# Both attention weights in one transfer, and TensorE kept at work until they are in

## The chip, the cores and the metric

The kernel runs on the 8 cores of one Trainium2 chip. The cores do not talk to each other: each has its own eighth of the batch and its own copy of the weights. The metric is device time in microseconds, the time of the slowest core.

## The reference

One layer of a graph network over 128 graphs of 64 nodes with 384 features, added to its input and normalised.

```
hi  = x @ W1_w[:384] + dep_emb @ W1_w[384:] + W1_b          # per edge, by its type
hj  = x @ W2_w[:384] + dep_emb @ W2_w[384:] + W2_b
rel = sum(hi * hj)                                          # over 384 features, for every pair of nodes
A   = softmax(where(adj, rel, -1e9))
h   = relu((A @ x) @ gcn_w + gcn_b)
out = layernorm(x + h @ Wo_w + Wo_b)
```

For edges of one type only, which is what the inputs have, `rel` between the nodes i and j is x_i M x_j plus a term of i, a term of j and a constant, with M = W1 W2^T (384 x 384) made of the first 384 rows of both weights. With c1 and c2 the constant vectors of the two sides (type embedding times the last 64 rows, plus bias), the vector terms are W1 c2 and W2 c1, and the constant is c1 . c2.

## The kernel before

Each core has 16 graphs, 1024 nodes, in two groups of 512 (`g` = 0, 1), each of four tiles of 128 nodes (`t`). The 384 features are three chunks of 128 (`KC` = 3). The weights and x come transposed where a product wants it so. There is one program for each engine, written out by hand, and semaphores between them; each engine does its list in the order written.

Products that need float32 accuracy are made of three passes at the faster float32r type: each operand is split into a high part, made by a copy that rounds (`w1T_hi`), and a low part, the rest (`w1T_lo`); hi-hi, hi-lo and lo-hi are added up in PSUM. The splits of the front are shared out as follows. ScalarE makes w1T_hi (L380, L383), then the hi parts of x0 (L386), M (L389), gcn_w (L392) and x1 (L395). VectorE makes w2T_hi (L496), w1T_lo (L501, L505), x0's low parts (L510) and M's (L515). GpSimd makes w2T_lo (L330), then gcn_w's low parts (L335), x1's (L340) and wo_w's.

The order of TensorE: five products of a matrix of ones with itself (L770, `WARM_UPS[0]`), whose result nobody reads; the row c1 (L776), which waits for `emb1`, made by VectorE (L484) from `w1e_emb_sb`; one more such product of ones; then M into `m_ps`, chunk by chunk of the summed feature. For the first chunk, e = 0, the order is hi-hi for the three parts of the rows, each as soon as its w1T_hi is there (L784), then lo-hi (L787), then hi-lo (L790). For e = 1 and 2 each part of the rows has its three passes together, when all splits of that chunk are there (L763 to L765, in the helper `product`). Each matmul moves 386 columns: 384 of W2, a column c2 (so that W1 c2 falls out of the same product) and a zero. c2 is computed by VectorE (L488), straight into column 384 of `w2T_sb`.

Behind M come z0 = M x for group 0 (L808 to L813), y0 = x gcn_w for its four tiles (L763 to L765 once more), the relevances of group 0 (L837), z1 and the first tile of y1, the aggregation of group 0 (L857), which needs the softmax of VectorE and ScalarE, and so on for group 1 up to the output products.

SyncE issues all loads, in this order: `w1e_emb` (L277), `w2e_emb` (L278), then for each e a transfer of w2T (L280) and one of w1T (L281), three of x0 (L283), gcn_w (L284), w2n, x1, adj, wo_w, two biases and the rows of x for the residual (L293). A weight transfer has 128 pieces of 1.5 KB, one for each partition.

Of the kernel before, what the change touches and what calls it, by code (L numbers as in the profile page):

```python
# [12 lines left out]
P = 128  # L13
CORES = 8
NEG = -1000000000.0
LN_EPS = 1e-05
WARM_UPS = (5, 1)


def adj_resnorm_kernel(  # L20
# [34 lines left out]
    YW = HID + 2  # L55

    ctx = ExitStack()
    with ctx:
        def sb(name, shape, dt=F32):
            return ctx.enter_context(nc.sbuf_tensor(name, shape, dt))  # L60
# [4 lines left out]
        def sem(name):  # L65
            return ctx.enter_context(nc.semaphore(name))


        w2T_sb = sb("w2T_sb", [P, KC, YW])
        w1T_sb = sb("w1T_sb", [P, KC, HID])  # L70
        w1T_hi = sb("w1T_hi", [P, KC, HID], F32R)
# [6 lines left out]
        emb1 = sb("emb1", [DEP, P])  # L78
# [74 lines left out]
                res[:].rearrange("p t d -> p (t d)"),  # L153
                w1T_sb[:].rearrange("p k d -> p (k d)")))

# [163 lines left out]
        def _(pool):  # L319
# [159 lines left out]
        def _(dve):  # L479
            nc.vector.memset(ones[:], 1.0).then_inc(ones_ready, 1)  # L480
            for padded in (w2T_sb[:], gcn_hi[:].bitcast(F32), gcn_lo[:].bitcast(F32)):
                nc.vector.memset(padded[:, :, HID + 1:YW], 0.0).then_inc(pad_zeroed, 1)
            dve.wait_ge(w1e_emb_in, 16)
            nc.vector.tensor_copy(emb1[:], w1e_emb_sb[:, HID:HID + 1].to_broadcast([DEP, P])).then_inc(emb1_ready, 1)  # L484

            dve.wait_ge(w2e_emb_in, 16)
            for c in range(KC):
                nc.vector.scalar_tensor_tensor(out=products[:, c * DEP:(c + 1) * DEP], in0=w2e_emb_sb[:, c, :], scalar=1.0,  # L488
                                               in1=emb1_row, op0=ALU.mult, op1=ALU.mult,
                                               accum_out=w2T_sb[:, c, HID:HID + 1]).then_inc(c2_ready, 1)  # L490

            dve.wait_ge(c2_ready, KC)
            dve.wait_ge(pad_zeroed, 1)
            for e in range(KC):
                dve.wait_ge(w2_in[e], 16)
                nc.vector.tensor_copy(w2T_hi[:, e, :], w2T_sb[:, e, :]).then_inc(w2_hi_ready, 1)  # L496
                if e == 0:
                    for c in range(KC):
                        o = slice(c * P, (c + 1) * P)
                        dve.wait_ge(w1_hi_ready, c + 1)  # L500
                        nc.vector.tensor_tensor(w1T_lo[:, 0, o], w1T_sb[:, 0, o], w1T_hi[:, 0, o].bitcast(F32),  # L501
                                                ALU.subtract).then_inc(w1_lo_ready, 1)
                else:
                    dve.wait_ge(w1_hi_ready, KC + e)
                    nc.vector.tensor_tensor(w1T_lo[:, e, :], w1T_sb[:, e, :], w1T_hi[:, e, :].bitcast(F32),  # L505
                                            ALU.subtract).then_inc(w1_lo_ready, 1)

# [252 lines left out]
        def _(pe):  # L760
# [19 lines left out]

            pe.wait_ge(w2_hi_ready, 1)
            for c in range(KC):
                pe.wait_ge(w1_hi_ready, c + 1)
                nc.tensor.matmul(m_ps[:, c, :], w1T_hi[:, 0, c * P:(c + 1) * P], w2T_hi[:, 0, :], start=True, stop=False)  # L784
            for c in range(KC):
                pe.wait_ge(w1_lo_ready, c + 1)
                nc.tensor.matmul(m_ps[:, c, :], w1T_lo[:, 0, c * P:(c + 1) * P], w2T_hi[:, 0, :], start=False, stop=False)  # L787
            pe.wait_ge(w2_lo_ready, 1)
            for c in range(KC):
                nc.tensor.matmul(m_ps[:, c, :], w1T_hi[:, 0, c * P:(c + 1) * P], w2T_lo[:, 0, :], start=False, stop=False)  # L790
            for e in range(1, KC):
                pe.wait_ge(w1_lo_ready, KC + e)
# [289 lines left out]
```

## Time and profile before

| | |
|---|---|
| median of 3 runs | 74.13 us (73.86 to 75.53) |
| the profiled execution | 74.12 us, span of its slowest core (core 3) 72.0 us |
| spans of the cores 0 to 7 | 70.4, 71.8, 71.9, 72.0, 71.9, 70.7, 71.6, 71.2 us |
| mean granted clock, cores 0 to 7 | 0.949, 0.937, 0.938, 0.929, 0.947, 0.966, 0.951, 0.968 |
| busy on core 3 | TensorE 62.0 us (86%), VectorE 40.8 (57%), ScalarE 30.1 (42%), GpSimd 29.6 (41%) |
| moved by the DMA queues of core 3 | 8.47 MB |
| chain that ended last, by engine | TensorE 60%, VectorE 12%, DMA 6%, ScalarE 5%, issue 4%, GpSimd 3% |

The profiled execution lies 2.1 us over the span of its slowest core, and at the median of the runs. Times in a timeline are microseconds from the span's start; a line stands for one instruction or several merged ones, and the start of the next line shows what one really took, since the duration of a matmul holds its tail, in which the next one already runs. The share of the span that an engine is busy says little on which engine ends a stage; the waits and the starts do.

### The profile page before, as it was taken

To read this page: it belongs to the slowest core of one execution; us is meant where nothing else is said; L and a number is where in the kernel's file an instruction comes from. 1 tells how busy PE (TensorE), PEld (TensorE's weight loads), DVE (VectorE), ACT (ScalarE), POOL (GpSimd) and SP (SyncE) were. 2 spreads that over 40 slices of the span, in tenths; PEclk is the share of its full clock that TensorE was granted. 3 is DMA by queue.
4 is the path that set the end of the run, shared out by engine and by line. 5 is a ranking of instruction groups with operands and counts; after the bars stand their busy time and mean duration, and the time that the engine had idled before them with its cause. 6 is when DMAs were issued, how large, how long until landed. Compare 5 with 4: busy or idle time off the path is not lost.

```text
span 72.0 us, 1125 instructions; the slowest of 8 cores (70.4 to 72.0 us)
## 1 busy us (share of the span) xinstructions
PE 62.0 (86%) x391; PEld 56.7 (79%) x391; DVE 40.8 (57%) x115; ACT 30.1 (42%) x65; POOL 29.6 (41%) x41
## 2 busy tenths in 40 slices
PE   4991999999999999999998999999999999990000
PEld 4941989978889997988887999989999999990000
DVE  1142343999851700798398086039797696998500
ACT  5203116973079622202924576220803379347000
POOL 5305532009539999999900000000006380176400
PEclk9999999999988888888999999999999999999755
DMA  0898999999999510000000000000000000723650
GB/s 4 181 184 230 263 306 351 318 333 308 338 373 289 186 79 41 0 5 0 0 0 0 9 0 0 0 0 0 5 0 0 9 0 0 259 78 141 219 189 11
DMA packets 4102, 8.47 MB, mean 118 GB/s; under 512 B 573, under 2 KB 2942, under 8 KB 4094
## 3 DMA queue, kind: packets, MB, share of 16 engines
q1 hardware_dynamic: 4094, 8.36, 37.3%
q8 instruction: 5, 0.08, 0.5%
q14 instruction: 3, 0.02, 0.2%
HBM read 6.79 MB, written 1.57 MB: 116 GB/s over the span
## 4 chain that ended last, share of the span: by engine, by line
PE 60%; DVE 12%; DMA 6%; ACT 5%; issue 4%; POOL 3%; SPq 2%; POOLq 0%; DVEq 0%
PE row_ps L763 11%; PE row_ps L764 11%; PE row_ps L765 10%; PE col_ps L857 8%; DMA w1T_sb<-in_w21T_dram 6%; DVE attnT L574 3%; PE col_ps L808 3%; PE col_ps L813 3%; PE col_ps L809 3%; PE att_ps L837 2%; ACT expd L411 2%; ACT normed L436 2%; POOL rstd L356 2%; PE row_ps L784 2%; DVE row_kept L583 2%
## 5 line engine op out<-in xcount | busy, mean ns | idle before, releaser
L356 POOL TENSOR_TENSOR rstd<-var_eps,minus_half 128x1 f32<-128x1 f32 x8 | 4.6, 583 | 23.7 <-DVE var_eps L640 23.7
L763 PE MATMUL row_ps<-gcn_hi,xT_hi 128*128 128x386 f32 x24 | 8.7, 361 | 0.0
L764 PE MATMUL row_ps<-gcn_lo,xT_hi 128*128 128x386 f32 x24 | 8.5, 354 | 0.0
L765 PE MATMUL row_ps<-gcn_hi,xT_lo 128*128 128x386 f32 x24 | 8.5, 354 | 0.0
L349 POOL TENSOR_TENSOR xb<-xb,wo_b_sb 128x384 f32<-128x384 f32 x8 | 8.3, 1075 | 0.0
L406 ACT ACTIVATE y_sb<-row_ps 128x386 f32<-128x386 f32 x8 | 4.0, 495 | 6.5 <-PE row_ps L765 6.5
L857 PEld LDWEIGHTS col_ps<-attnT,y_sb 128*128 128x128 f32 x48 | 5.6, 192 | 0.5 <-DVE attnT L574 0.5
L857 PE MATMUL col_ps<-attnT,y_sb 128*128 128x128 f32 x48 | 5.8, 277 | 0.2 <-DVE attnT L574 0.2
L411 ACT ACTIVATE expd<-masked,neg_max 128x64 f32<-128x64 f32 x8 | 2.7, 338 | 7.2 <-DVE neg_max L553 7.2
L427 ACT ACTIVATE h_sb<-col_ps,gcn_b_sb 128x512 f32<-128x512 f32 x6 | 4.1, 689 | 3.6 <-PE col_ps L857 3.6
L625 DVE TENSOR_TENSOR res<-row_ps,xb 128x384 f32<-128x384 f32 x8 | 4.4, 554 | 1.9 <-PE row_ps L765 1.1
L330 POOL TENSOR_TENSOR w2T_lo<-w2T_sb,w2T_hi 128x386 fp32r<-128x386 f32 x3 | 3.0, 1005 | 5.8 <-DVE w2T_hi L496 5.8
L580 DVE TENSOR_SCALAR row_term<-y_sb,c1c 128x4 f32<-128x4 f32 x2 | 0.8, 387 | 7.8 <-ACT y_sb L406 7.8
L340 POOL TENSOR_TENSOR xT_lo<-xT_sb,xT_hi 128x512 fp32r<-128x512 f32 x3 | 4.3, 1453 | 2.0 <-ACT xT_hi L395 2.0
L436 ACT ACTIVATE normed<-res,shift,rstd 128x384 f32<-128x384 f32 x6 | 4.0, 702 | 2.5 <-POOL shift L361 2.5
L763 PEld LDWEIGHTS row_ps<-gcn_hi,xT_hi 128*128 128x128 f32 x24 | 4.9, 204 | 0.1
L764 PEld LDWEIGHTS row_ps<-gcn_lo,xT_hi 128*128 128x128 f32 x24 | 4.9, 204 | 0.1
L765 PEld LDWEIGHTS row_ps<-gcn_hi,xT_lo 128*128 128x128 f32 x24 | 4.9, 203 | 0.0
L335 POOL TENSOR_TENSOR gcn_lo<-gcn_sb,gcn_hi 128x384 fp32r<-128x384 f32 x3 | 2.8, 962 | 5.0 <-ACT gcn_hi L392 5.0
L630 DVE BATCH_NORM_STATS2 stats<-res 128x6 f32<-128x384 f32 x8 | 4.5, 561 | 0.0
L598 DVE TENSOR_TENSOR h_lo<-h_sb,h_hi 128x512 fp32r<-128x512 f32 x6 | 4.2, 693 | 0.6 <-ACT h_hi L431 0.5
L401 ACT ACTIVATE z_sb<-col_ps,w2c 128x512 f32<-128x512 f32 x6 | 3.8, 681 | 1.4 <-PE col_ps L765 1.4
(109 smaller groups left out, 157.5 us busy)
## 6 DMA issues: line engine op xcount, KB each, us to landing
xb<-in_xn_dram SPq DMA_DIRECT2D x2, 768.0 KB, 16.2
out_dram<-normed SPq DMA_DIRECT2D x8, 192.0 KB, 2.0
xT_sb<-in_xT_dram SPq DMA_DIRECT2D x3, 256.0 KB, 7.7
xT_sb<-in_xT_dram SPq DMA_DIRECT2D x1, 768.0 KB, 11.8
w2T_sb<-in_w21T_dram SPq DMA_DIRECT2D x3, 192.0 KB, 4.8
w1T_sb<-in_w21T_dram SPq DMA_DIRECT2D x3, 192.0 KB, 5.6
gcn_sb<-in_gcn_w_dram SPq DMA_DIRECT2D x1, 576.0 KB, 9.6
normed<-in_w2n_dram SPq DMA_DIRECT2D x1, 576.0 KB, 9.9
```

Source lines behind the costliest of these rows:

```text
L340: nc.gpsimd.tensor_tensor(xT_lo[1][:, c, :], xT_sb[1][:, c, :], xT_hi[1][:, c, :].bitcast(F32), ALU.subtract).then_inc(x_lo_ready[1], 1)
L349: nc.gpsimd.tensor_tensor(xb[g][:, t, :], xb[g][:, t, :], wo_b_sb[:], ALU.add).then_inc(xb_ready, 1)
L356: nc.gpsimd.tensor_tensor(rstd[:, t:t + 1], var_eps[:, t:t + 1], minus_half[:, t:t + 1], ALU.pow).then_inc(rstd_ready, 1)
L411: nc.scalar.activation(expd[:, t, :], masked[:, t, :], ACT.Exp, bias=neg_max[:, t:t + 1], accum_out=exp_sum[:, t:t + 1]).then_inc(exp_done, 1)
L436: nc.scalar.activation(normed[g][:, t, :], res[:, t, :], ACT.Identity, bias=shift[:, t:t + 1], scale=rstd[:, t:t + 1]).then_inc(norm_done, 1)
L598: nc.vector.tensor_tensor(h_lo[g][:, c, :], h_sb[:, c, :], h_hi[g][:, c, :].bitcast(F32), ALU.subtract).then_inc(h_lo_ready, 1)
L625: nc.vector.tensor_tensor(res[:, t, :], row_ps[:, t, 0:HID], xb[g][:, t, :], ALU.add).then_inc(res_ready, 1)
L630: nc.vector.bn_stats(stats[:, t, :], res[:, t, :]).then_inc(stats_ready, 1)
L763: nc.tensor.matmul(out_ap, hi_l, hi_r, start=first, stop=False)
L764: nc.tensor.matmul(out_ap, hi_l, lo_r, start=False, stop=False)
L765: return nc.tensor.matmul(out_ap, lo_l, hi_r, start=False, stop=last)
L857: mm = nc.tensor.matmul(col_ps[:, c, o], y_sb[g][:, t, c * P:(c + 1) * P], attnT[:, o], start=True, stop=True)
```

## The change

The two weights become two views of one tensor `w21_sb`, 3 x 2 x 384 elements in each partition, which lie in the same order in memory as in `w21T`. One transfer fills it: 128 pieces of 9 KB. It has one semaphore, `w21_in`. `w1e_emb` is now issued by ScalarE, ahead of its table load. VectorE computes c2 into a small tensor `c2_col` of its own, splits it with two small instructions into the last columns of `w2T_hi` and `w2T_lo`, and makes `emb1` between these, behind c2 instead of ahead of it. The splits of W2 have 384 columns, not 386, and that of w1T_hi is one instruction for every chunk, e = 0 too. TensorE has six products of ones instead of one between the row c1 and M, and M runs for every chunk as it did for e = 0, in the order hi-hi, lo-hi, hi-lo over the three parts of the rows. The number of M's matmuls stays 27. The last lines that change are a view for a branch that isn't taken and a scalar operand that moves with c2.

```diff
-WARM_UPS = (5, 1)
+WARM_UPS = (5, 6)
...
-        w2T_sb = sb("w2T_sb", [P, KC, YW])
-        w1T_sb = sb("w1T_sb", [P, KC, HID])
+        w21_sb = sb("w21_sb", [P, KC, 2, HID])
+        w2T_sb, w1T_sb = w21_sb[:, :, 0, :], w21_sb[:, :, 1, :]
+        c2_col = sb("c2_col", [P, KC, 2])
...
-            sp.dma_start(w1e_emb_sb[:], w1e_emb).then_inc(w1e_emb_in, 16)
             sp.dma_start(w2e_emb_sb[:], w2e_emb).then_inc(w2e_emb_in, 16)
-            for e in range(KC):
-                sp.dma_start(w2T_sb[:, e, 0:HID], w21T[:, e, 0, :]).then_inc(w2_in[e], 16)
-                sp.dma_start(w1T_sb[:, e, :], w21T[:, e, 1, :]).then_inc(w1_in[e], 16)
+            sp.dma_start(w21_sb[:].rearrange("p k w d -> p (k w d)"),
+                         w21T.rearrange("p k w d -> p (k w d)")).then_inc(w21_in, 16)
...
+            act.dma_start(w1e_emb_sb[:], w1e_emb).then_inc(w1e_emb_in, 16)
             act.wait_ge(ones_ready, 1)
             nc.scalar.activation(act_warm[:], ones[:, 0:1], ACT.Exp).then_inc(act_warmed, 1)
 
-            act.wait_ge(w1_in[0], 16)
-            for c in range(KC):
-                o = slice(c * P, (c + 1) * P)
-                nc.scalar.activation(w1T_hi[:, 0, o], w1T_sb[:, 0, o], ACT.Identity).then_inc(w1_hi_ready, 1)
-            for e in range(1, KC):
-                act.wait_ge(w1_in[e], 16)
+            act.wait_ge(w21_in, 16)
+            for e in range(KC):
                 nc.scalar.activation(w1T_hi[:, e, :], w1T_sb[:, e, :], ACT.Identity).then_inc(w1_hi_ready, 1)
...
-            dve.wait_ge(w1e_emb_in, 16)
-            nc.vector.tensor_copy(emb1[:], w1e_emb_sb[:, HID:HID + 1].to_broadcast([DEP, P])).then_inc(emb1_ready, 1)
-
             dve.wait_ge(w2e_emb_in, 16)
             for c in range(KC):
                 nc.vector.scalar_tensor_tensor(out=products[:, c * DEP:(c + 1) * DEP], in0=w2e_emb_sb[:, c, :], scalar=1.0,
                                                in1=emb1_row, op0=ALU.mult, op1=ALU.mult,
-                                               accum_out=w2T_sb[:, c, HID:HID + 1]).then_inc(c2_ready, 1)
+                                               accum_out=c2_col[:, c, 0:1]).then_inc(c2_ready, 1)
 
             dve.wait_ge(c2_ready, KC)
             dve.wait_ge(pad_zeroed, 1)
+            nc.vector.tensor_copy(w2T_hi[:, :, HID:YW], c2_col[:]).then_inc(c2_hi_ready, 1)
+            dve.wait_ge(w1e_emb_in, 16)
+            nc.vector.tensor_copy(emb1[:], w1e_emb_sb[:, HID:HID + 1].to_broadcast([DEP, P])).then_inc(emb1_ready, 1)
+            dve.wait_ge(c2_hi_ready, 1)
+            nc.vector.tensor_tensor(w2T_lo[:, :, HID:YW], c2_col[:], w2T_hi[:, :, HID:YW].bitcast(F32),
+                                    ALU.subtract).then_inc(c2_lo_ready, 1)
+            dve.wait_ge(w21_in, 16)
             for e in range(KC):
...
-                nc.vector.tensor_copy(w2T_hi[:, e, :], w2T_sb[:, e, :]).then_inc(w2_hi_ready, 1)
...
+                nc.vector.tensor_copy(w2T_hi[:, e, 0:HID], w2T_sb[:, e, :]).then_inc(w2_hi_ready, 1)
+                dve.wait_ge(w1_hi_ready, e + 1)
+                nc.vector.tensor_tensor(w1T_lo[:, e, :], w1T_sb[:, e, :], w1T_hi[:, e, :].bitcast(F32),
+                                        ALU.subtract).then_inc(w1_lo_ready, 1)
...
+            pe.wait_ge(c2_hi_ready, 1)
+            for e in range(KC):
+                pe.wait_ge(w2_hi_ready, e + 1)
+                pe.wait_ge(w1_hi_ready, e + 1)
+                for c in range(KC):
+                    nc.tensor.matmul(m_ps[:, c, :], w1T_hi[:, e, c * P:(c + 1) * P], w2T_hi[:, e, :], start=(e == 0),
+                                     stop=False)
+                pe.wait_ge(w1_lo_ready, e + 1)
+                for c in range(KC):
+                    nc.tensor.matmul(m_ps[:, c, :], w1T_lo[:, e, c * P:(c + 1) * P], w2T_hi[:, e, :], start=False, stop=False)
+                pe.wait_ge(c2_lo_ready, 1)
                 pe.wait_ge(w2_lo_ready, e + 1)
                 for c in range(KC):
-                    o = slice(c * P, (c + 1) * P)
-                    mm = product(m_ps[:, c, :], w1T_hi[:, e, o], w1T_lo[:, e, o], w2T_hi[:, e, :], w2T_lo[:, e, :],
-                                 False, e == KC - 1)
+                    mm = nc.tensor.matmul(m_ps[:, c, :], w1T_hi[:, e, c * P:(c + 1) * P], w2T_lo[:, e, :], start=False,
+                                          stop=(e == KC - 1))
```

## Rows read from the trace of the kernel before

**Rows 1.** Waits of TensorE, core 3: engine, line, releaser: us in total, times, longest
```profile
PE row_ps L784 <- ACT w1T_hi L380: 1.7, 1, 1.7
...
PE col_ps L857 <- DVE attnT L574: 0.2, 1, 0.2
```

**Rows 2.** Timeline of core 3, the front: start us, us, engine, line, operation, tiles
```profile
0.73 0.45 SPq L277 DMA_DIRECT2D w1e_emb_sb<-in_w1e_emb_dram  x1
...
1.24 0.36 SPq L278 DMA_DIRECT2D w2e_emb_sb<-in_w2e_emb_dram  x1
...
3.56 0.23 DVE L488 SCALAR_TENSOR_TENSOR products<-w2e_emb_sb 128x65 f32<-128x65 f32 x1 [0.47 <-DMA w2e_emb_sb<-in_w2e_emb_dram]
...
4.00 0.43 SPq L281 DMA_DIRECT2D w1T_sb<-in_w21T_dram  x1
4.01 0.08 DVE L488 DVE_READ_ACCUMULATOR products<-w2e_emb_sb 128x1 f32 x1
...
6.48 0.71 ACT L380 ACTIVATE w1T_hi<-w1T_sb 128x128 fp32r<-128x128 f32 x3 [4.25 <-DMA w1T_sb<-in_w21T_dram]
...
11.22 0.53 ACT L383 ACTIVATE w1T_hi<-w1T_sb 128x384 fp32r<-128x384 f32 x1 [2.01 <-DMA w1T_sb<-in_w21T_dram]
```

**Rows 3.** Timeline of core 3, TensorE's matmuls up to z0
```profile
1.05 2.50 PE L770 MATMUL col_ps<-ones 128*128 128x128 f32 x10 [1.05 <-DVE ones L480]
3.34 1.49 PE L776 MATMUL att_ps<-w1e_emb_sb,emb 65*128 65x384 f32 x2
4.62 0.63 PE L770 MATMUL col_ps<-ones 128*128 128x128 f32 x2
6.93 1.30 PE L784 MATMUL row_ps<-w2T_hi,w1T_hi 128*128 128x386 f32 x3 [1.68 <-ACT w1T_hi L380]
...
11.95 0.53 PE L763 MATMUL row_ps<-w2T_hi,w1T_hi 128*128 128x386 f32 x1
...
12.27 0.52 PE L764 MATMUL row_ps<-w2T_lo,w1T_hi 128*128 128x386 f32 x1
...
12.86 0.34 PE L763 MATMUL row_ps<-w2T_hi,w1T_hi 128*128 128x386 f32 x1
...
13.03 0.34 PE L764 MATMUL row_ps<-w2T_lo,w1T_hi 128*128 128x386 f32 x1
...
14.50 0.47 PE L808 MATMUL col_ps<-xT_hi,m_hi 128*128 128x512 f32 x1
```

**Rows 4.** Timeline of core 3, the splits on VectorE and GpSimd
```profile
4.89 0.36 DVE L496 CAST w2T_hi<-w2T_sb 128x386 fp32r<-128x386 f32 x1 [0.80 <-DMA w2T_sb<-in_w21T_dram]
5.34 1.00 POOL L330 TENSOR_TENSOR w2T_lo<-w2T_sb,w2T_hi 128x386 fp32r<-128x386 f32 x1 [2.95 <-DVE w2T_hi L496]
...
9.24 0.56 DVE L505 TENSOR_TENSOR w1T_lo<-w1T_sb,w1T_hi 128x384 fp32r<-128x384 f32 x1 [1.45 <-ACT w1T_hi L383]
```

**Rows 5.** Timeline of core 1, TensorE: first fast matmul of M, and z0
```profile
10.37 0.34 PE L764 MATMUL row_ps<-w2T_lo,w1T_hi 128*128 128x386 f32 x1
...
13.65 0.48 PE L808 MATMUL col_ps<-xT_hi,m_hi 128*128 128x512 f32 x1
```

**Rows 6.** Windows of core 3: busy us of each engine, granted clock, DMA share, GB/s
```profile
4.00:5.00 1.00, 1.00 (x4) 0.66 (x2) 0.20 (x3) 0.00 (x0) 0.00 (x0) 1.00 0.77 149
...
12.00:13.00 1.00, 1.00 (x5) 1.00 (x4) 0.81 (x2) 0.82 (x2) 0.00 (x0) 1.00 1.01 332
...
18.00:20.00 2.00, 2.00 (x9) 1.61 (x9) 1.78 (x9) 0.00 (x0) 0.94 (x1) 0.92 0.99 341
20.00:24.00 4.00, 4.00 (x21) 3.81 (x20) 1.54 (x7) 3.79 (x7) 3.08 (x3) 0.81 0.97 319
...
34.00:36.00 2.00, 2.00 (x10) 1.61 (x9) 0.62 (x2) 2.00 (x10) 2.00 (x3) 0.97 0.00 0
```

**Rows 7.** Timeline of core 3: gcn_w's low parts, and the last tile of y0 copied out
```profile
16.14 2.80 POOL L335 TENSOR_TENSOR gcn_lo<-gcn_sb,gcn_hi 128x384 fp32r<-128x384 f32 x3 [4.97 <-ACT gcn_hi L392]
...
28.66 0.49 ACT L406 ACTIVATE y_sb<-row_ps 128x386 f32<-128x386 f32 x1 [1.29 <-PE row_ps L765]
```

More of the change, by code:

```diff
@@ L153, in adj_resnorm_kernel @@
                 res[:].rearrange("p t d -> p (t d)"),
-                w1T_sb[:].rearrange("p k d -> p (k d)")))
+                w21_sb[:].rearrange("p k w d -> p (k w d)")))
         att_ps = ps("att_ps", [P, TILES, P])
@@ L163, in adj_resnorm_kernel @@
         type_row_ps = att_ps[0:1, 0:2, NODES:P]
-        w1_in, w2_in = ([sem(f"{w}_in{e}") for e in range(KC)] for w in ("w1", "w2"))
+        w21_in = sem("w21_in")
         w1e_emb_in, t_dep_in, w2n_in, gcn_b_in, gcn_in, wo_in, wo_b_in, adj_in = (
@@ L192, in adj_resnorm_kernel @@
         pad_zeroed = sem("pad_zeroed")
+        c2_hi_ready, c2_lo_ready = sem("c2_hi_ready"), sem("c2_lo_ready")
         row_col_ready = sem("row_col_ready")
@@ L329, in _ @@
                 pool.wait_ge(w2_hi_ready, e + 1)
-                nc.gpsimd.tensor_tensor(w2T_lo[:, e, :], w2T_sb[:, e, :], w2T_hi[:, e, :].bitcast(F32),
+                nc.gpsimd.tensor_tensor(w2T_lo[:, e, 0:HID], w2T_sb[:, e, :], w2T_hi[:, e, 0:HID].bitcast(F32),
                                         ALU.subtract).then_inc(w2_lo_ready, 1)
@@ L480, in _ @@
             nc.vector.memset(ones[:], 1.0).then_inc(ones_ready, 1)
-            for padded in (w2T_sb[:], gcn_hi[:].bitcast(F32), gcn_lo[:].bitcast(F32)):
-                nc.vector.memset(padded[:, :, HID + 1:YW], 0.0).then_inc(pad_zeroed, 1)
-            dve.wait_ge(w1e_emb_in, 16)
-            nc.vector.tensor_copy(emb1[:], w1e_emb_sb[:, HID:HID + 1].to_broadcast([DEP, P])).then_inc(emb1_ready, 1)
+            for padded in (c2_col[:, :, 1:2], gcn_hi[:, :, HID + 1:YW].bitcast(F32), gcn_lo[:, :, HID + 1:YW].bitcast(F32)):
+                nc.vector.memset(padded, 0.0).then_inc(pad_zeroed, 1)
             dve.wait_ge(w2e_emb_in, 16)
@@ L489, in _ @@
                                                in1=emb1_row, op0=ALU.mult, op1=ALU.mult,
-                                               accum_out=w2T_sb[:, c, HID:HID + 1]).then_inc(c2_ready, 1)
+                                               accum_out=c2_col[:, c, 0:1]).then_inc(c2_ready, 1)
             dve.wait_ge(c2_ready, KC)
             dve.wait_ge(pad_zeroed, 1)
-            for e in range(KC):
-                dve.wait_ge(w2_in[e], 16)
-                nc.vector.tensor_copy(w2T_hi[:, e, :], w2T_sb[:, e, :]).then_inc(w2_hi_ready, 1)
-                if e == 0:
-                    for c in range(KC):
-                        o = slice(c * P, (c + 1) * P)
[L500 to L506, printed above, removed]
+            nc.vector.tensor_copy(w2T_hi[:, :, HID:YW], c2_col[:]).then_inc(c2_hi_ready, 1)
[5 more added lines that the diff above has]
+            dve.wait_ge(w21_in, 16)
+            for e in range(KC):
+                nc.vector.tensor_copy(w2T_hi[:, e, 0:HID], w2T_sb[:, e, :]).then_inc(w2_hi_ready, 1)
+                dve.wait_ge(w1_hi_ready, e + 1)
+                nc.vector.tensor_tensor(w1T_lo[:, e, :], w1T_sb[:, e, :], w1T_hi[:, e, :].bitcast(F32),
+                                        ALU.subtract).then_inc(w1_lo_ready, 1)
             for c in range(KC):
@@ L528, in _ @@
                 o = slice(c * P, (c + 1) * P)
-                nc.vector.scalar_tensor_tensor(out=products[:, o], in0=c1_row_ps[:, o], scalar=w2T_sb[:, c, HID:HID + 1],
+                nc.vector.scalar_tensor_tensor(out=products[:, o], in0=c1_row_ps[:, o], scalar=c2_col[:, c, 0:1],
                                                in1=ident[:], op0=ALU.mult, op1=ALU.mult,
@@ L777, in _ @@
             warm_up(WARM_UPS[1])
[L781 to L792, printed above, removed]
+            pe.wait_ge(c2_hi_ready, 1)
[9 more added lines that the diff above has]
+                pe.wait_ge(c2_lo_ready, 1)
                 pe.wait_ge(w2_lo_ready, e + 1)
                 for c in range(KC):
-                    o = slice(c * P, (c + 1) * P)
-                    mm = product(m_ps[:, c, :], w1T_hi[:, e, o], w1T_lo[:, e, o], w2T_hi[:, e, :], w2T_lo[:, e, :],
-                                 False, e == KC - 1)
+                    mm = nc.tensor.matmul(m_ps[:, c, :], w1T_hi[:, e, c * P:(c + 1) * P], w2T_lo[:, e, :], start=False,
+                                          stop=(e == KC - 1))
                     if e == KC - 1:
```

## The prediction

> **What bounds the kernel now.** I read the waits first. Once it has started, TensorE waits twice in the whole span: 1.7 us for the first piece of w1T_hi, and later 0.2 us for the transposed attention weights [rows 1]. So from the first matmul of the weight product (M, written to m_ps) the engine is the chain, and what moves the end of M moves what follows. The timeline of the front shows what M's start hangs on. SyncE issues eight transfers one after the other, from 0.73 us to 4.43 us, ahead of the x chunks. The first w1 chunk is used by ScalarE at 6.48 us, the last at 11.22 us, 7.2 us after its issue at 4.00 [rows 2].
>
> The timeline of TensorE is the second half [rows 3]. The five warm-ups take 1.05 to about 3.34, the c1 row matmul the next 1.28 us (3.34 to 4.62), one warm-up follows and then the engine is idle until 6.93. M's 27 matmuls begin at 6.93, and z0 begins at 14.50. Nothing is waited for in between that would explain 7.5 us. Their spacing does: 0.32 us from 11.95 to 12.27, but 0.17 from 12.86 to 13.03, for the same 386 columns; that is the engine at the 1.2 GHz level and then near the 2.4 GHz level. The granted clock of the profile reads 1.00 in both stretches [rows 6], so the level is read from the spacing. Some 19 of the 27 matmuls ran at the slow level. Core 1 had the change of level at 10.37 and began z0 at 13.65 [rows 5]; core 3 at 12.6 to 12.86. On the eight cores it lies between these two, 10.3 to 12.8 us, which is 3.4 to 5.9 us after the engine took up unbroken work at about 6.9. The 4.2 us of warm-up work before did not bring it on any core, or the idle time after it lost it.
>
> **The change, part by part.** All against the profiled execution of before, span 72.0, time 74.12, which is the median of the three runs (74.13).
>
> 1. Landing of the weights. Six issues become one, w1e_emb goes to ScalarE's queue, so w2e_emb is issued at 0.73 and the weights at about 0.73 + 0.41 = 1.15 instead of 1.65 to 4.43 [rows 2]. Bytes to move until they are in: 1.18 MB of weights and 0.23 MB of the two small ones. With 1.5 KB pieces the queue moved 149 GB/s in 4 to 5 us; when pieces of 4.6 KB and more were under way it moved 332 GB/s in 12 to 13 us and 319 in 20 to 24 [rows 6]. No row shows 9 KB pieces. Bounds: 1.41 MB at 332 GB/s is 4.2 us, at 190 (a mean of the early stage, estimated between its 1 us stretches) 7.4 us. The small transfer shows about 2.3 us from issue to use (1.24 to 3.56 [rows 2]), of which I count 1.3 as the delay to the first byte. From 2.0 the landing is then 6.2 at best and 9.4 at worst. I take 6.8, near the fast bound, since the pieces are nearest to the large ones, with 0.6 for the slowest of the 16 engines. ScalarE's first split now takes a whole chunk, 384 columns, so M could start at 6.8 + 0.55 = 7.4 (VectorE's split takes 0.56 for the like [rows 4]).
>
> 2. The warm-ups. VectorE now does c2 first: w2e_emb is in at 0.73 + 2.3 = 3.05; the three products take 3.56 to 4.09, so 0.53; a 3-element copy and two semaphore steps about 0.2; the copy of emb1, taken like one product, 0.23 [rows 2]. The c1 row matmul so starts at about 4.2, not 3.34, with an idle stretch of some 0.8 us before it. Then 1.28 for it, as before for 384 columns, and a warm-up has 128 of the same type, a third, 0.43 (five took 2.5 us with the tail of the last [rows 3]); six are 2.6: TensorE is free at 8.1. This is later than the weights (7.4), so M starts at 8.1, **1.2 us later than before**. The weights may land up to 0.7 us later than I say at no cost; that is the cover of item 1. If it goes, TensorE stands idle.
>
> 3. The clock. TensorE's unbroken work now begins at 4.2 instead of 6.9. With the same delay of 3.4 to 5.9 us the spacing goes to 0.175 at 7.6 to 10.1. At the middle, 8.9, M has 0.8 us of slow matmuls (2.5 of them) and 24.5 x 0.175 = 4.3 us of fast ones: it ends at 8.1 + 0.8 + 4.3 = 13.2, at the bounds 12.8 and 13.9; z0 starts 0.2 later. Against 14.50 on core 3 this is 1.1 us earlier (0.4 to 1.5), against core 1's 13.65 it is 0.2 (from 0.65 earlier to 0.4 later). The time is that of the slowest core, and core 1 with 71.8 us is nearly as slow as core 3, so I count **0.7 us**, between the two.
>
> 4. The order of the product. Every chunk now waits in the order hi-hi, lo-hi, hi-lo. The need at full speed: three matmuls take 0.53, and w2T_lo comes from GpSimd at 1.0 us a chunk [rows 4], first at 6.8 + 0.36 + 1.1 = 8.3, then 9.3 and 10.3. M asks for them at 9.2, 10.8 and 12.4. VectorE gives w1T_lo at 0.92 a chunk: 7.9, 8.8, 9.8, asked for at 8.6, 10.2, 11.8. Cost nothing; were the landing 8 us, the first hi-lo would wait about 0.3. The hi part's extra column, now of its own copies, is ready near 4 us.
>
> 5. What is behind. SyncE's queue is free 3 us earlier, and x0, gcn_w and the rest come earlier by about 2 to 3 us; none ended a wait of TensorE [rows 1]. gcn_lo was done at 18.94 and y0 did not begin before 20.8; it moves with M, as gcn_hi stands behind m_hi on ScalarE, and it keeps its margin [rows 7]. ScalarE's DMA issue delays its table load by half a us, which then waits for the weights in any case.
>
> 6. The 0.81 stage. From about 19 us the granted clock is 0.81 (0.92 in 18 to 20, 0.81 in 20 to 24 [rows 6]). It lasts some 15 us on core 3 (0.97 again in 34 to 36). TensorE's own work is the chain up to 28.7, when the last tile of y0 is done [rows 7]; afterwards the attention weights of group 0 (VectorE, ScalarE) are about equally long. I count no change here. The Trainium skill, "TensorE: Matmul & The Clock Gate", Part 1, speaks against the change: it says that a die goes to 13/16 some 5 to 20 us after its third core begins dense matmuls. The trace agrees in the level, 0.81. By that rule, dense work that begins earlier brings the stage earlier; the sum by it is the stage rival's, below, instead of 73.4.
>
> Sum: 74.12 - 0.7 = **73.4 us**, 1% below the median of before.
>
> **The rivals.**
>
> Stage rival: the 0.81 stage comes earlier by as much as the fast matmuls do (about 3 us), keeps its length, and so takes in 3 us more of the part where TensorE is the chain, giving up 3 us of the part where it isn't. Price 3 x 0.19 = 0.6 us, time 74.0. For it: the stage began on core 3 about 6 us after its change of level and 8 after core 1's [rows 3, 5, 6], so dense work does precede it. Against it: one onset can't tell whether it follows the work or the start of the program, and nothing says that it keeps its length. It is the mechanism behind which the skill's rule stands.
>
> Early clock rival: the 0.8 us idle stretch at 3.4 doesn't count, the level changes before 8 us, M ends at 12.8 on every core. z0 starts 1.5 us earlier on core 3 and 0.7 on core 1. If the slowest core is one of core 3's kind, as it is in this execution, all 1.5 count: 72.6. Against: before, warm-ups and c1 followed each other with hardly a pause for 4.2 us and changed no core's level.
>
> Slower rival, late landing: the one transfer lands at 8.5 us or later, since no 9 KB piece is known and all eight cores read at once. TensorE then pauses for 1 us or more between warm-ups and M, as it did for 1.7 us before, begins M at the slow level, and M takes the 7.0 us it takes now (6.7 on core 1, 7.5 on core 3). Landing 8.5: M 9.1 to 16.1, 1.7 us later, time 75.8; landing 9.4: 76.8. It decides from about 8.5; between 7.5 and 8.5 the pause is short and the end is 13.7 to 14.5, no change. For it: the last w1 chunk took 7.2 us for 0.2 MB [rows 2]. Against: it stood behind five others, all in small pieces.
>
> No-effect rival: what the warm-ups are for fails even without a pause, the level changes at 10.3 to 12.8 as before: M from 8.1 ends at 13.7 to 15.1, z0 0.3 to 0.8 us later, time 74.6.
>
> **How the numbers follow.** Main case 0.45; stage rival 0.17 (74.0); early clock 0.16 (72.6); late landing 0.10 (75.8 to 76.8); no effect 0.08 (74.6); the rest, 0.04, is spread over both sides. The range takes main case, stage and no-effect rivals and most of the early one: 72.3 to 74.9. A measurement of this kernel can tell about 2% from no change, so faster means below 72.65 and slower above 75.6. Faster: over half of early clock and a tail of the main case, 0.14. Slower: late landing, 0.10. Within 2%: 0.76.
>
> **What would show it.** The first w1T_hi of ScalarE at 6.2 to 7.5 us: landing right. M's first matmul at 8.0 to 8.2 with warm-ups right ahead of it: item 2. Spacing 0.17 by 10.1 at the latest on every core: item 3. z0 at 13.0 to 14.1. TensorE's wait on attnT still near 0.2: the gain was passed on. Onset of 0.81 before 17: stage rival. It is wrong if a wait above 0.5 us stands at M's first matmul, if w2T_lo ends a wait, or if z0 is earlier and the span isn't.

## The result: 3% slower, by the weights that land together

The changed kernel takes 76.43 us (median of 4 runs, 76.07 to 76.79) against 74.04 for the one before; the ratio is 1.031 (95% interval 1.027 to 1.036). A second comparison (e10 against the same runs of before as e9) gave 1.031 again (1.026 to 1.037). All ratios here compare fast executions only, since each kernel has some in which a die or a single core runs longer; of e2 that leaves five of ten, and its profile is of one that is left out, of 75.83 us. The prediction said 73.4 us with a range of 72.3 to 74.9 and a chance of 0.10 for slower.

The profile after is of an execution of 76.59 us, 0.2 over the median, with a span of 74.4 us on core 3. The helper tensors show as `w_sb` (w21_sb) and `c_col` (c2_col), since numbers are left out of names. The first lines to read are those of TensorE on core 3, from the timeline; columns as in [rows 3].

```profile
1.05 2.50 PE L763 MATMUL col_ps<-ones 128*128 128x128 f32 x10 [1.05 <-DVE ones L477]
...
4.90 1.65 PE L769 MATMUL att_ps<-w1e_emb_sb,emb 65*128 65x384 f32 x2 [1.35 <-DVE emb L490]
...
6.34 2.77 PE L763 MATMUL col_ps<-ones 128*128 128x128 f32 x12
...
9.85 1.31 PE L779 MATMUL row_ps<-w2T_hi,w1T_hi 128*128 128x386 f32 x3 [0.74 <-ACT w1T_hi L380]
...
13.20 0.99 PE L779 MATMUL row_ps<-w2T_hi,w1T_hi 128*128 128x386 f32 x3
14.03 0.70 PE L783 MATMUL row_ps<-w2T_hi,w1T_lo 128*128 128x386 f32 x3
...
17.15 0.47 PE L799 MATMUL col_ps<-xT_hi,m_hi 128*128 128x512 f32 x1 [0.33 <-ACT m_hi L386]
```

M starts at 9.85, not at 6.93 [rows 3], and z0 at 17.15, not at 14.50. The six warm-ups are through by 9.1, so that TensorE stands idle again, now for 0.74 us, and still begins M at the slow level. What it waits for is in the next lines, of ScalarE, VectorE and GpSimd on the same core, and in two windows of the granted clock and the DMA rate (columns as in [rows 6]).

```profile
9.18 1.35 ACT L380 ACTIVATE w1T_hi<-w_sb 128x384 fp32r<-128x384 f32 x3 [6.31 <-DMA w_sb<-in_w21T_dram]
...
9.63 1.00 POOL L330 TENSOR_TENSOR w2T_lo<-w_sb,w2T_hi 128x384 fp32r<-128x384 f32 x1 [7.23 <-DVE w2T_hi L496]
9.74 1.31 DVE L498 TENSOR_TENSOR w1T_lo<-w_sb,w1T_hi 128x384 fp32r<-128x384 f32 x1 [0.20 <-ACT w1T_hi L380]
...
11.24 0.54 DVE L498 TENSOR_TENSOR w1T_lo<-w_sb,w1T_hi 128x384 fp32r<-128x384 f32 x1
```

```profile
4.00:6.00 2.00, 1.10 (x2) 0.80 (x3) 0.89 (x9) 0.00 (x0) 0.00 (x0) 1.00 0.86 198
...
20.00:24.00 4.00, 4.00 (x19) 3.33 (x18) 2.63 (x13) 1.27 (x4) 4.00 (x5) 1.00 0.96 370
```

The first split of w1 starts at 9.18 where it started at 6.48 [rows 2]; on the eight cores it is 8.3 to 9.6. The last bytes of the weights do come sooner (9.18 against the 11.22 of [rows 2]), but the first ones come 2.7 us later, and M can begin with the first ones. The clock of 20 to 24 us reads 1.00; the 0.81 stage of [rows 6] isn't there.

Two lines of TensorE's waits: the wait for the transposed attention weights has grown from 0.2 us [rows 1] to 1.0, and M's first matmul still waits, 0.7 us instead of 1.7.

```profile
PE col_ps L848 <- DVE attnT L567: 1.0, 1, 1.0
...
PE row_ps L779 <- ACT w1T_hi L380: 0.7, 1, 0.7
```

### The profile page after: what moved, and what is told of

It is laid out like the page before. It is cut to its first block, busy times and chain, and to the rows that moved or that the text cites. A ratio compares the mean times of both kernels' runs of the same rounds, so it can differ in the third digit from the quotient of the medians.

```text
span 74.4 us, 1141 instructions; the slowest of 8 cores (71.2 to 74.4 us)
## 1 busy us (share of the span) xinstructions
PE 62.2 (84%) x401; PEld 56.3 (76%) x401; DVE 42.5 (57%) x115; ACT 29.5 (40%) x63; POOL 29.5 (40%) x41
## 4 chain that ended last, share of the span: by engine, by line
PE 56%; DVE 14%; DMA 11%; ACT 5%; issue 4%; POOL 3%; SPq 1%; POOLq 0%; DVEq 0%
DMA w_sb<-in_w21T_dram 11%; PE row_ps L756 8%; PE row_ps L757 8%; PE row_ps L758 8%; PE col_ps L848 8%; PE row_ps L779 4%; DVE attnT L567 3%; PE row_ps L783 3%; PE col_ps L799 3%; PE col_ps L800 3%; PE col_ps L804 3%; PE att_ps L828 2%; PE row_ps L787 2%; ACT expd L408 2%; POOL rstd L356 2%
## 5 line engine op out<-in xcount | busy, mean ns | idle before, releaser
L356 POOL TENSOR_TENSOR rstd<-var_eps,minus_half 128x1 f32<-128x1 f32 x8 | 4.6, 583 | 24.2 <-DVE var_eps L633 24.2
L330 POOL TENSOR_TENSOR w2T_lo<-w_sb,w2T_hi 128x384 fp32r<-128x384 f32 x3 | 3.4, 1123 | 8.3 <-DVE w2T_hi L496 8.3
L763 PEld LDWEIGHTS col_ps<-ones 128*128 128x128 f32 x22 | 5.0, 331 | 1.7 <-DVE ones L477 1.0
L763 PE MATMUL col_ps<-ones 128*128 128x128 f32 x22 | 5.3, 428 | 1.0 <-DVE ones L477 1.0
L573 DVE TENSOR_SCALAR row_term<-y_sb,c1c 128x4 f32<-128x4 f32 x2 | 1.3, 646 | 7.3 <-ACT y_sb L403 7.3
## 6 DMA issues: line engine op xcount, KB each, us to landing
gcn_sb<-in_gcn_w_dram SPq DMA_DIRECT2D x1, 576.0 KB, 10.6
```

The source lines that it names most:

```text
L356: nc.gpsimd.tensor_tensor(rstd[:, t:t + 1], var_eps[:, t:t + 1], minus_half[:, t:t + 1], ALU.pow).then_inc(rstd_ready, 1)
L763: nc.tensor.matmul(col_ps[:, 0, 0:P], ones[:], ones[:], start=True, stop=True)
```

## The experiments

Each ratio is to runs of the kernel before on the same chip, with its 95% interval. There were three chips: one for e1 to e8, one for e9 to e12, one for e13. Each start is read from one profile. "z0" is the start of the first matmul of z0, the range that of the eight cores of the profile; in the changed kernel it was 15.0 to 17.2, in the profile of before 13.7 to 14.5.

| run | what differs | ratio | M's first split of w1 | z0 |
|---|---|---|---|---|
| e9 | before, unchanged | 1.001 (0.998 to 1.005) | 6.2 to 6.5 | 13.6 to 14.4 |
| e10 | changed, unchanged | 1.031 (1.026 to 1.037) | 8.4 to 9.2 | 15.4 to 17.6 |
| e1 | changed, six transfers | 1.005 (1.001 to 1.010) | 5.4 to 8.1 | 14.3 to 15.3 |
| e2 | changed, three transfers | 0.996 (0.990 to 1.003) | 4.8 to 7.4 | 14.0 to 15.4 |
| e3 | changed, nothing behind the one transfer | 1.032 (1.020 to 1.043) | 8.3 to 10.0 | 15.6 to 18.3 |
| e5 | changed, warm-ups (5, 1) | 1.037 (1.032 to 1.042) | 8.3 to 10.0 | 16.1 to 18.5 |
| e6 | changed, warm-ups (5, 10) | 1.018 (1.013 to 1.024) | 8.2 to 9.7 | 15.0 to 16.4 |
| e7 | changed, w2T_lo behind w1T_lo | 1.027 (1.021 to 1.034) | 8.4 to 9.6 | 15.2 to 17.2 |
| e11 | changed, emb1 first | 1.042 (1.035 to 1.049) | 8.3 to 9.5 | 15.4 to 18.0 |
| e4 | before, warm-ups (5, 5) | 0.994 (0.989 to 0.999) | 6.6 to 7.2 | 13.9 to 14.6 |
| e12 | before, the new order of M | 1.002 (0.999 to 1.005) | 6.1 to 6.7 | 13.9 to 14.5 |
| e8 | three transfers, emb1 first, (5, 5) | 0.990 (0.987 to 0.994) | 5.1 to 6.9 | 13.5 to 14.6 |
| e13 | as e8, warm-ups (7, 4) | 0.991 (0.987 to 0.994) | 4.9 to 7.1 | 13.7 to 14.8 |

### e1_six and e2_three: the transfer cut up again

```diff
-            sp.dma_start(w21_sb[:].rearrange("p k w d -> p (k w d)"), ...).then_inc(w21_in, 16)
+            for e in range(KC):                                   # e2; e1 has two for each e
+                sp.dma_start(w21_sb[:, e].rearrange("p w d -> p (w d)"),
+                             w21T[:, e].rearrange("p w d -> p (w d)")).then_inc(w21_in[e], 16)
```

Each split waits for its own piece.

> The changed kernel with its one weight transfer cut back into the six of 1.5 KB pieces, each split waiting for its own piece; warm-ups (5, 6), the order of M, c2_col and the two queues stay as changed. Theory 'one landing' (the loss is that the first split now waits for the last byte): the first w1T_hi starts near 6.2 to 7.0 us instead of 8.3 to 9.6, M starts at 8.5 to 9.2, as soon as the six warm-ups are through, without a wait on w1T_hi, and z0 begins at 13.5 to 15; time 73.3 to 74.6, ratio to before 0.99 to 1.007. Rival 'order and warm-ups' (the loss is the late c1 row, the warm-ups and the strict order of the passes): z0 at 15.5 or later and a ratio of 1.02 or more.

> The changed kernel with three weight transfers, one for each chunk, of 3 KB pieces. Theory 'one landing': the first chunk (0.39 MB) is in at 6.0 to 6.8, as early as the first two of the six small ones, and the last by 8.5 to 10; ratio 0.985 to 1.005, as e1_six or a little better, since three issues are saved. Rival 'large pieces are slow' (pieces beyond some size move no faster in this stage): the last chunk's split starts later than in e1_six by over 0.5 us.

Everything else of the change stays in these two, and the loss is gone: 1.005 and 0.996. So some 2.6 of the 3.1 points hang on the one landing. M started at 8.4 to 9.1 in e1, right behind the warm-ups, as expected; z0 came up to 0.3 us later than the theory's 15 on the two cores (0 and 5) whose matmuls were slow until 10.8 and 11.5. The first split of w1 was spread wider than expected in both, and the last chunk of e2 came later than the 8.5 to 10 of the theory. But the rival on large pieces fell too. The three splits on core 5 of e2 show it:

```profile
4.81 0.53 ACT L381 ACTIVATE w1T_hi<-w_sb 128x384 fp32r<-128x384 f32 x1 [1.94 <-DMA w_sb<-in_w21T_dram]
...
8.99 0.53 ACT L381 ACTIVATE w1T_hi<-w_sb 128x384 fp32r<-128x384 f32 x1 [3.65 <-DMA w_sb<-in_w21T_dram]
...
9.94 0.53 ACT L381 ACTIVATE w1T_hi<-w_sb 128x384 fp32r<-128x384 f32 x1 [0.43 <-DMA w_sb<-in_w21T_dram]
```

The last chunk's split started at 10.0 to 11.0 on the eight cores of e1 (1.5 KB pieces), at 9.5 to 11.1 in e2 (3 KB) and the whole of it at 8.3 to 9.6 in the changed kernel (9 KB). The one transfer does bring the last byte 1 to 1.5 us sooner. It can't bring the first chunk sooner, as there is no first chunk.

The 0.996 of e2 alone carries little: over all its executions the median is 75.57 us, against 74.95 for before. The profile shows where its execution lost time, on the slowest core, 3:

```profile
PE col_ps L849 <- DVE attnT L568: 2.1, 1, 2.1
```

Behind this wait the granted clock is 0.50 from 41 to 45 us. That is far behind the front, whose z0 is at 14.80 on this core. Whether three transfers make such a stretch more frequent was not tried. The reading that several landings undo the loss does not hang on e2: over all executions e1 has a median of 75.09 us, and e8 below one of 73.45, against 74.30 for the runs of before beside it.

### e3_alone: is it what shares the queue?

```diff
+            sp.wait_ge(w21_in, 16)      # ahead of x0 and all later loads
```

> The changed kernel, but SyncE waits for the weights before it issues x0 and all that follows, so that nothing shares the DMA engines with the one transfer but the two small ones. Theory 'slowest engine and memory' (the 16 engines each move their eight 9 KB pieces at the rate that the memory gives to eight cores at once, and what is queued behind does not matter): first w1T_hi still at 8.0 to 9.6 on the eight cores. Rival 'shared queue' (x0, gcn_w and the rest, issued from 1.7 us on, take part of the rate): it starts at 6.5 to 7.3, as predicted. In both, x0 then comes 2 to 3 us later than M's end asks for it, so the time rises to 77 to 79; this run is for the landing, not for the time.

The first split started at 8.3 to 10.0 with nothing else queued, so the later loads don't delay the weights. On core 5, the latest:

```profile
9.97 1.35 ACT L381 ACTIVATE w1T_hi<-w_sb 128x384 fp32r<-128x384 f32 x3 [7.10 <-DMA w_sb<-in_w21T_dram]
```

The time of 77.1 us lies in the expected 77 to 79 only because this chip is slower (before: 74.95); the ratio is that of the changed kernel, so the later x0 cost next to nothing. On the four cores where M ended early, at 14.5 to 15.2, z0 waited for it (it began 1.1 to 1.7 us behind M's last matmul instead of 0.66); on the other four, the later ones, M's end at 16.6 to 17.6 had made room for it.

### e9_before_again and e10_after_again: the two kernels once more

> The kernel before, unchanged, for a profile on the chip where the experiments run. In the profile that the prediction rests on it had a stage of granted clock 0.81 from about 19 us; the changed kernel and all eight experiments had none. Theory 'the stage belongs to that execution or chip': no 0.81 here, z0 at 13.6 to 14.6 again, and from z0 to the aggregation of group 0 24.1 us on each core instead of 24.6 to 25.2 in that profile; ratio 1.00. Rival 'the stage belongs to the kernel' (its way of loading TensorE in the first 18 us brings it, the others' does not): the stage is there again, and then part of what the changed kernel lost at the front was given back behind it.

> The changed kernel, unchanged, beside the same runs of before as the experiments. Ratio 1.027 to 1.036 again, w1T_hi at 8.2 to 9.7; it is the base for e5, e6, e7 and e11. If it lies outside, the differences between these have to be taken against this one instead.

Neither had a granted clock of 0.81. From z0 to the aggregation of group 0 there were 24.0 to 24.8 us in e9 and 24.2 in e10; in the profile of before it had been 24.4 to 25.6. So the stage belongs to that execution, and the rise of the wait for attnT to 1.0 us isn't the change's doing: e9 waits 0.9 to 1.6 us there.

e9 had something better to show. On core 0 TensorE was at the fast level from M's first matmul, and the order is that of before:

```profile
6.68 0.77 PE L784 MATMUL row_ps<-w2T_hi,w1T_hi 128*128 128x386 f32 x3 [1.60 <-ACT w1T_hi L380]
...
7.82 0.69 PE L790 MATMUL row_ps<-w2T_lo,w1T_hi 128*128 128x386 f32 x3
9.44 0.45 PE L763 MATMUL row_ps<-w2T_hi,w1T_hi 128*128 128x386 f32 x1 [0.93 <-DVE w1T_lo L505]
...
11.68 0.44 PE L763 MATMUL row_ps<-w2T_hi,w1T_hi 128*128 128x386 f32 x1 [0.39 <-DVE w1T_lo L505]
...
14.40 0.47 PE L808 MATMUL col_ps<-xT_hi,m_hi 128*128 128x512 f32 x1 [0.88 <-ACT m_hi L389]
```

Its z0 comes at 14.40, later than on core 2 of the same execution, which ran at the slow level until 10.6 and had z0 at 13.85. Core 5, fast from the start too, had it at 13.93, and the six that began at the slow level at 13.6 to 14.3. The fast engine waits for the second chunk, for the third, and at the end for ScalarE, which was at x0's splits. In the kernel before the slow level fills time in which the weights are still on their way.

### e4_before_warm5 and e12_before_order: one part alone, on the kernel before

```diff
-WARM_UPS = (5, 1)
+WARM_UPS = (5, 5)          # e4
```

> The kernel before with five warm-ups instead of one between the row c1 and M, nothing else. Four more at 0.43 us end at about 6.8, just ahead of M's start at 6.5 to 7.2. Theory 'unbroken work brings the clock up before M or early in it': spacing 0.17 on every core by 9.5 instead of 10.3 to 12.8, z0 earlier by 0.7 to 1.5 us, ratio 0.98 to 0.995. Rival 'the clock does not count': level changes as before, or what is gained in M is lost behind z0, ratio 0.997 to 1.003.

> The kernel before, with M's second and third chunk in the order hi-hi, lo-hi, hi-lo over all parts, each pass waiting for its own split only; nothing else. M's hi-hi passes of the last chunk no longer wait for w2T_lo and w1T_lo. Theory 'in before TensorE is never short of splits at the slow level': no effect, ratio 0.998 to 1.003. Rival 'the order helps where the last chunk is late' (core 3, whose w1T_hi of the last chunk came at 11.2): z0 0.2 to 0.5 us earlier, ratio 0.992 to 0.997.

e4 brings the fast level to M's first matmul on seven of eight cores (the eighth from 9.0 on) and z0 hardly moves: 13.9 to 14.6, where it was to come 0.7 to 1.5 us earlier. From M's start to z0 there are 6.6 to 7.5 us, against 6.6 to 7.7 in e9. The waits of core 0 say where the gain went:

```profile
PE row_ps L763 <- DVE w1T_lo L505: 0.8, 1, 0.8
PE row_ps L784 <- ACT w1T_hi L380: 0.7, 1, 0.7
```

The ratio, 0.994 (some 0.4 us), is within what was expected, but not for the reason given: what was gained came behind z0, where there were 23.1 to 24.7 us up to the aggregation instead of 24.0 to 24.8. Why is not shown. The order of the passes alone does nothing to the time that the interval can tell, 1.002.

### e5_warm1, e6_warm10 and e11_after_emb: what the clock adds once the landing is late

```diff
-WARM_UPS = (5, 6)
+WARM_UPS = (5, 1)          # e5; (5, 10) in e6; e11 moves emb1's copy ahead of the c2 products
```

> The changed kernel with one warm-up between the row c1 and M, as before, all else as changed. M starts at the same time, 8.9 to 10.3, when the one transfer is in. Theory 'clock counts where data does not bind': TensorE is idle for 2 us or more ahead of M, so M begins at the slow level on all eight cores and z0 is at 16.5 to 17.6 on all (of the changed kernel four cores had it at 15.0 to 16.3); since the slowest core decides and three cores were slow already, ratio 1.03 to 1.045. Rival 'the warm-ups do nothing': the ratio and the starts of z0 are those of the changed kernel, 1.027 to 1.036 and a spread of 15.0 to 17.2.

> The changed kernel with ten warm-ups between the row c1 and M, so that they last until 10.0 to 10.8 us, past every landing. Theory 'clock counts': TensorE never pauses, all cores have the 0.17 us spacing from M's first matmul, M takes 4.8 to 5.3 us since its splits are ahead, z0 at 15.2 to 16.2 on all cores; ratio 1.01 to 1.025, so that of the 3% some third is the level of the clock after the pause and two thirds the landing. Rival 'only the landing': M starts 0.4 to 1 us later than in the changed kernel and the ratio rises to 1.035 or more.

> The changed kernel with emb1 copied by VectorE ahead of the c2 products, as in before; the rest as changed. The row c1 starts 0.8 to 1 us earlier, at 3.5 to 4.3, the six warm-ups end at 7.4 to 8.2, and the wait for the one transfer that follows grows from 0.2 to 1.2 us to 1.0 to 2.0. Theory 'landing binds': M starts at 8.9 to 10.3 as before this edit, more cores lose the fast level in the longer pause, ratio 1.03 to 1.042. Rival 'the late row c1 costs': ratio below 1.025.

All three ratios came out in the ranges of the first theory; the starts of z0 spread wider than it had them in e5 and e6. With one warm-up M starts slow everywhere (1.037); with six it is mixed, three of eight cores fast at the start both in the first profile and in e10; with ten the pause is 0.4 us at most, six of eight are fast (not all, as expected), and the ratio is 1.018, though M starts up to 1.2 us later than the weights allow. From M's start to z0 there were 5.3 to 6.1 us in e6, not 4.8 to 5.3: TensorE waited for w1T_lo, above all on cores 2 and 7. These are TensorE's lines on core 5 of e5 and on core 1 of e6:

```profile
10.69 1.30 PE L779 MATMUL row_ps<-w2T_hi,w1T_hi 128*128 128x386 f32 x3 [3.63 <-ACT w1T_hi L380]
11.94 1.33 PE L783 MATMUL row_ps<-w2T_hi,w1T_lo 128*128 128x386 f32 x3
```

```profile
6.53 4.14 PE L763 MATMUL col_ps<-ones 128*128 128x128 f32 x20
10.42 0.77 PE L779 MATMUL row_ps<-w2T_hi,w1T_hi 128*128 128x386 f32 x3
11.19 0.80 PE L783 MATMUL row_ps<-w2T_hi,w1T_lo 128*128 128x386 f32 x3
```

So of the 3.1 points roughly 1.3 are the level of the clock on the cores that lacked it, and 1.8 are left for the landing and for what ten warm-ups cost themselves; this is an estimate across two chips, with intervals of half a point on either side. With pieces that land one by one (e1) the loss is 0.5 points in all. e11 has the row c1 earlier, as it should, and is the slowest of all, 1.042: the warm-ups end sooner and the pause grows to 0.5 to 2.0 us. More cores than in the changed kernel, five, began M fast in spite of it, where the theory had fewer, but on three of these M was slowed down in its middle; the windows of core 1 of e11:

```profile
8.00:10.00 2.00, 0.60 (x3) 0.47 (x3) 1.07 (x2) 1.27 (x4) 0.82 (x1) 1.00 0.99 309
10.00:12.00 2.00, 1.50 (x5) 1.34 (x5) 2.00 (x4) 1.78 (x4) 1.24 (x2) 0.70 1.04 343
12.00:14.00 2.00, 2.00 (x8) 2.00 (x8) 2.00 (x3) 0.00 (x0) 1.32 (x2) 0.50 1.04 329
```

Here the granted clock itself shows the 1.2 GHz level, 0.50.

### e7_pool_later: two engines on the same splits

```diff
                 pool.wait_ge(w2_hi_ready, e + 1)
+                pool.wait_ge(w1_lo_ready, e + 1)
```

> The changed kernel, where GpSimd begins w2T_lo of a chunk only when VectorE has finished that chunk's w1T_lo, so the two don't run side by side. In the changed kernel VectorE's first w1T_lo took 1.31 us beside GpSimd's split of 1.00, and 0.55 without it. Theory 'the two engines slow each other when both read from SBUF': w1T_lo takes 0.55 each time, lo-hi of the first chunk starts 0.5 us earlier on the cores with the fast clock; but hi-lo then waits for w2T_lo, so that z0 moves by less than 0.4 us either way: ratio 1.02 to 1.035. Rival 'the 1.31 us is something else' (a wait for ScalarE's w1T_hi, a cold start): it stays at 1.31.

VectorE's first w1T_lo now took 0.56 us, and the second, which fell beside GpSimd's w2T_lo, took 1.40 (core 1 of e7; GpSimd's split began at 9.76):

```profile
9.05 0.56 DVE L499 TENSOR_TENSOR w1T_lo<-w_sb,w1T_hi 128x384 fp32r<-128x384 f32 x1 [0.20 <-ACT w1T_hi L381]
...
9.79 1.40 DVE L499 TENSOR_TENSOR w1T_lo<-w_sb,w1T_hi 128x384 fp32r<-128x384 f32 x1
```

So the slowing comes from the two working side by side; the expectation that each would take 0.55 us held for the first alone. Moving it about gains nothing that shows: 1.027 with an interval that holds 1.031.

### e8_three_emb and e13_three_w7: three transfers and an earlier row c1

```diff
-            sp.dma_start(w21_sb[:].rearrange("p k w d -> p (k w d)"), ...)
+            # (here: three transfers, one for each e, as in e2)
...
+            dve.wait_ge(w1e_emb_in, 16)      # emb1 ahead of the c2 products
+            nc.vector.tensor_copy(emb1[:], ...)
...
-WARM_UPS = (5, 6)
+WARM_UPS = (5, 5)          # e13: (7, 4)
```

> Three weight transfers as in e2_three, emb1 copied by VectorE ahead of the c2 products instead of behind them, and five warm-ups instead of six. The row c1 starts at 3.4 to 3.9 instead of 4.4 to 5.5, and with 1.28 + 2.15 us behind it TensorE is free at 6.9 to 7.4 instead of 8.3 to 9.4. Theory 'landing and warm-ups are the two ends that M starts from': M starts at 7.0 to 8.0 at the fast level on most cores and then waits for the last chunk (split at 9.5 to 11.1 in e2_three), so z0 comes at 13.3 to 14.6; ratio 0.98 to 0.992, below e2_three's 0.996. Rival 'the last chunk binds alone': z0 at 14.0 to 15.4 as in e2_three and the ratio 0.993 to 1.0.

> e8_three_emb with warm-ups (7, 4) instead of (5, 5): TensorE's idle stretch ahead of the row c1 is filled, the total of warm-up work stays about equal, so that it works unbroken from 1.05 us to M. Theory 'a pause of 0.4 to 0.9 us ahead of the row c1 costs the fast level at M's start': the spacing is 0.17 at M's first matmul on at least six of eight cores (two or fewer in e8_three_emb), M starts at 7.1 to 7.8, z0 at 13.0 to 14.0 since the last chunk's splits bind; ratio 0.980 to 0.990. Rival 'the last chunk binds' : z0 13.4 to 14.5 and the ratio 0.988 to 0.995, as e8_three_emb.

e8 is 1% faster than before: 0.990, with an interval that leaves out 1, though under the 2% that the prediction took as what can be told. M starts at 7.0 to 7.7. My expectation was wrong on the clock: one core of eight was fast at M's first matmul, not most. e13 fills the idle stretch ahead of the row c1, and then six of eight are fast there, one of them from its second matmul on. That speaks for the stretch as what cost the level, on one profile of each. But the ratio is 0.991, the same, for z0 stays at 13.7 to 14.8: the rival's reading. On core 5 of e13, fast from its second matmul, the engine waits in M's middle:

```profile
8.25 0.69 PE L788 MATMUL row_ps<-w2T_lo,w1T_hi 128*128 128x386 f32 x3
9.49 0.77 PE L780 MATMUL row_ps<-w2T_hi,w1T_hi 128*128 128x386 f32 x3 [0.55 <-ACT w1T_hi L381]
10.59 0.79 PE L784 MATMUL row_ps<-w2T_hi,w1T_lo 128*128 128x386 f32 x3 [0.34 <-DVE w1T_lo L499]
```

## Why the prediction was wrong

**What bounds the kernel.** This reading was half of it. I read 7.5 us of M and a slow spacing, saw no wait in between, and took the clock for the cause. The waits were absent because a slow engine never catches up with the data; e9's cores 0 and 5 and e4 show that a fast one does, and gets to z0 no sooner. Two limits lay on top of each other, and the list of waits names only the upper one. This is not what made the time come out wrong: had everything landed at 6.8, as item 1 had it, a fast engine would have found its data. The change set a third limit ahead of both, since M can't begin before the last byte is in.

**Item 1, the landing,** is the step that failed. Predicted 6.8 us, measured 8.3 to 9.6, inside the bounds of 6.2 and 9.4 but for 0.2, and on the side that I did not take. 1.41 MB from 2.0 us to 8.3 or 9.6 are 224 and 186 GB/s; the slow bound was 190. I chose the rate by the size of the pieces, from a later stage. The row of the early stage [rows 6] was the nearer one: the profile after moved 198 GB/s in 4 to 6 us with 9 KB pieces. The packets in the trace say more. The first piece of the weights started at 2.3 to 2.8 us, not at 2.0. A 9 KB piece took 0.50 to 0.65 us in the mean of each core, where the quickest tenth took 0.35. The last sixteen pieces, about one for each engine, ended over 0.8 to 1.4 us, where I had allowed 0.6 for the slowest engine. So both the rate and the spread were worse than I took them. e3 rules out the loads behind (0.55 to 0.67 us for a piece with nothing behind). Whether it is the eight cores that read at once was not tried and stays open. The prediction's own sign of being wrong is there, a wait above 0.5 us at M's first matmul (0.7 on core 3).

**Item 2, the warm-ups.** Their length was right (six ended 2.6 to 2.8 us after they began), their start was not: the row c1 began at 4.5 to 5.3, not at 4.2, since w2e_emb was used at 3.6 to 4.4, not at 3.05; that it now shares the engines with the large transfer and with w1e_emb is the likely reason, not a shown one. TensorE was free at 8.7 to 9.5, and the cover of 0.7 us that item 1 was to have was smaller than its error.

**Item 3, the clock.** The onset of the fast level lay at 9 to 15 us, not at 7.6 to 10.1, and five of eight cores began M slow. The delay was counted from the row c1 as if the work went on unbroken; with the pause ahead of M filled (e6) six of eight were fast. The length of the pause alone does not say which core loses the level: in the profile after, cores 1, 4 and 7, which began M at the fast level, had the longest pauses, 0.8 to 1.2 us. As for the gain of 0.7 us that the fast level was to bring, on the kernel before it brought some 0.4 (e4), and not by an earlier z0. A slip in the sum besides: M's upper bound comes out at 13.7, not 13.9; nothing hangs on it.

**Item 4, the order.** That it costs nothing holds for the time of the kernel before (e12), with two terms wrong. z0 was to start 0.2 us behind M's end. On all eight cores it began 0.66 us behind the start of M's last matmul, where before it was 0.24 on core 3 and 0.17 to 0.62 on the eight: the new order ends the three parts of M together, so ScalarE's first copy of M comes 0.02 us behind that matmul's start and not 0.38 ahead of it. And w1T_lo took 1.31 us beside GpSimd, not 0.56, and on the cores with the fast level lo-hi waited 0.2 to 0.5 us for it. The row of 0.56 [rows 4] had been taken where GpSimd was idle; of before, cores 0 and 2 had durations of 1.0 to 1.1 in the same line, which I had not looked at.

**Item 5** held in its effect: nothing that is queued behind ended a wait of TensorE. But x0 came only about 1 us earlier on most cores, not 2 to 3: its last piece was in at 10.7 to 12.2, before at 12.1 to 13.0.

**Item 6, the 0.81 stage.** That it would cost nothing was right in effect, and luck: I had it stay, and it was gone, since the stage is of that execution (e9), not of the kernel. The stage rival fell with it. The Trainium skill, "TensorE: Matmul & The Clock Gate", Part 1, says that three cores of a die with dense matmuls bring it; here eight cores had them in 15 profiles, and one of them shows the stage; the measurement decides.

**The rivals.** Late landing, with 0.10, is what happened, in mechanism and in size: 75.8 to 76.8 for a landing at 8.5 to 9.4, measured 76.43. Only its pause was shorter than its 1 us or more on most cores, since the warm-ups ended later too. It was priced from the right row and given too little weight, because its bound was seen as the far end of a range rather than as the rate of that stage. The other three did not come.

## What to carry to other kernels

When a product works through chunks, one large transfer trades the first byte for the last: it brought the last 1 to 1.5 us sooner than several did and the first 2.7 us later (core 3), and the consumer started with the first. Cut it at least at the size of the consumer's chunk: both three transfers and six undo the loss. Whether three are better than six is not settled here, as the intervals of e1 and e2 overlap and e8 differs from e1 in more than the cut. Take a rate from the same stage of the kernel, not from the same size of piece; and before a slow clock is called the bound, ask whether a fast engine would find its data there, since a slow one shows no waits.

## What the hardware showed that I had not expected

The 128x384 subtraction of VectorE takes 0.54 to 0.56 us alone and 1.31 to 1.40 beside a like one of GpSimd's (0.86 to 1.33 us on its side); which of the two runs into the other follows the order in which they are let go (e7).

Breaks of 2 us and less go together with a lost level, but not in a way that one break's length tells: with an idle stretch of 0.3 to 0.9 us ahead of the row c1 one core of eight was fast at M's start (e8), without it six (e13), and in the profile after the cores with the longest pauses were those that began M at the fast level. The level was also lost late: in e11 M began fast behind a pause of 1.7 us on core 1, waited 0.5 us more, and the granted clock fell to 0.50 within 2 us of M's start; on core 3 of e2 it fell to 0.50 some 1.3 us after a wait of 2.1 us had ended.
